# Interleaving wide and narrow score units within a query chunk of causal attention

**Profiler page.** How to read it: one execution, slowest core, us unless ns; L and a number is a source line. 1 busy time by engine, 2 the same in 40 slices (tenths; PEclk the granted TensorE clock), 3 DMA queues, 4 the chain that set the end, 5 groups by cost and what they waited for, 6 DMA issues and landing times.

```text
span 1302.9 us, 21540 instructions
## 1 busy us (share of the span) xinstructions
PE 1212.4 (93%) x6356; PEld 614.7 (47%) x6356; DVE 986.7 (76%) x1265; ACT 746.6 (57%) x924; POOL 277.6 (21%) x363
## 2 busy tenths in 40 slices
PE   6999789999999999999999996999999999999997
PEld 5777423333333333379777772333333333333985
DVE  4876277878878878887878663878878878888774
ACT  3434167777767777751343423767777777777322
POOL 3151112222132122111011321122132123122110
PEclk9999889999999999999999997999999999999999
DMA  7044914164263351110210457063253353411201
GB/s 261 2 181 147 138 59 81 36 115 52 62 113 42 74 93 54 33 51 33 70 64 1 176 124 159 1 116 47 68 100 48 81 83 56 91 33 33 51 33 65
DMA packets 43302, 101.93 MB, mean 78 GB/s; under 512 B 10272, under 2 KB 18592, under 8 KB 36512
## 3 DMA queue, kind: packets, MB, share of 16 engines
q1 hardware_dynamic: 43232, 101.09, 34.2%
HBM read 58.87 MB, written 25.43 MB: 65 GB/s over the span
## 4 chain that ended last, share of the span: by engine, by line
PE 66%; DVE 14%; issue 7%; ACT 7%; POOL 3%; DMA 2%; DVEq 0%; ACTq 0%; POOLq 0%; SPq 0%
PE pc L549 31%; PE pa L536 7%; PE pd L487 6%; DVE acc L1128 6%; ACT probs L784 6%; PE pb L536 5%; PE pd L558 2%; PE pc L661 2%; PE pd L475 2%; PE pc L461 2%; PE pb L452 2%; PE pb L506 2%; POOL probs L880 1%; PE pc L506 1%; DVE stats L915 1%
## 5 line engine op out<-in xcount | busy, mean ns | idle before, releaser
L1128 DVE TENSOR_TENSOR acc<-acc,probs 128x1024 f32<-128x1024 f32 (+2 forms) x528 | 554.7, 1051 | 101.9 <-POOL probs L880 51.9
L549 PE MATMUL pc<-probs,vb 128*64 128x512 f32 (+3 forms) x2560 | 549.7, 549 | 6.4 <-POOL probs L880 3.5
L784 ACT ACTIVATE probs<-pa 128x1024 f32<-128x1024 f32 x320 | 300.9, 940 | 268.6 <-PE pa L536 239.4
L880 POOL TENSOR_SCALAR_AFFINE_SELECT probs<-probs 128x256 f32<-128x256 f32 x256 | 191.7, 765 | 664.7 <-ACT probs L784 662.5
L549 PEld LDWEIGHTS pc<-probs,vb 128*64 128x64 f32 x2560 | 155.6, 137 | 261.7 <-issue 185.4
L784 ACT ACTIVATE probs<-pb 128x1024 f32<-128x1024 f32 (+1 forms) x320 | 273.2, 854 | 0.0
L536 PE MATMUL pa<-qs,ks 49*128 49x512 f32 (+1 forms) x640 | 154.9, 481 | 25.1 <-ACT probs L784 10.6
L536 PEld LDWEIGHTS pa<-qs,ks 49*128 49x128 f32 x640 | 60.6, 186 | 238.5 <-ACT probs L784 169.2
L536 PE MATMUL pb<-qs,ks 49*128 49x512 f32 (+2 forms) x640 | 120.5, 373 | 30.2 <-ACT probs L784 29.4
L1123 DVE TENSOR_TENSOR acc<-probs,probs 128x1024 f32<-128x1024 f32 x48 | 58.7, 1223 | 48.1 <-ACT probs L784 48.1
L536 PEld LDWEIGHTS pb<-qs,ks 49*128 49x128 f32 x640 | 61.6, 189 | 49.5 <-ACT probs L784 49.5
(11 more groups left out here) (133 smaller groups left out, 1388.3 us busy)
## 6 DMA issues: line engine op xcount, KB each, us to landing
vb<-slots SPq DMA_DIRECT2D x16, 1024.0 KB, 11.3
rden<-rden_scratch SPq DMA_DIRECT2D x32, 512.0 KB, 6.0
qs<-qk_scratch SPq DMA_DIRECT2D x96, 128.0 KB
ks<-qk_scratch SPq DMA_DIRECT2D x96, 128.0 KB
qk_scratch<-q_parts SPq DMA_DIRECT2D x8, 1024.0 KB, 4.1
qk_scratch<-k_parts SPq DMA_DIRECT2D x8, 1024.0 KB, 4.2
x_sb<-in_x SPq DMA_DIRECT2D x8, 512.0 KB, 3.6
out<-x_sb SPq DMA_DIRECT2D x8, 512.0 KB, 2.9
```

Of the source, the lines that this page charges most:

```text
L549: last = mm(pc[h * LAT:(h + 1) * LAT, c % 2, off:], vb[par][:, j, h * LAT:(h + 1) * LAT], probs[u % NP_BUF][:, h, off:], start=u in FIRST, ...
L784: A(probs[u % NP_BUF][:, :, off:], scores[u % 2][:, :, off:], ACT.Exp, scale=SCALE).then_inc(exped, 1)
L880: g.affine_select(out=tile, in_=tile, compare_op=ALU.is_ge, fill=0.0, base=0, pattern=[[0, 2], [1, P]], channel_multiplier=-1).then_inc(ma ...
L1128: v.tensor_tensor(a, a, probs[u % NP_BUF][:, :, off:], ALU.add).then_inc(summed, 1)
```

**Starting point.**

| what | before |
|---|---|
| time, median of 3 runs (lowest to highest) | 1303.02 us (1302.91 to 1304.62) |
| the profiled execution: its own time | 1304.65 us |
| its span in the trace | 1302.9 us |
| TensorE matmul busy | 1212.4 us, 93% |
| TensorE weight load busy | 614.7 us, 47% |
| VectorE busy | 986.7 us, 76% |
| ScalarE busy | 746.6 us, 57% |
| GpSimd busy | 277.6 us, 21% |
| mean granted TensorE clock | 0.986 |
| chain that ended last, by engine | TensorE 66%, VectorE 14%, issue 7%, ScalarE 7%, GpSimd 3%, DMA 2% |

**Task.**

```python
q = (x @ Wq + bq).reshape(Bv, Tv, N_HEAD, HEAD_DIM)
k = (x @ Wk + bk).reshape(Bv, Tv, N_HEAD, LATENT)
v = (x @ Wv + bv).reshape(Bv, Tv, N_HEAD, LATENT)
qc = jnp.einsum('bthd,dl->bthl', q, Wc)
att = jnp.einsum('bthl,bshl->bhts', qc, k) * SCALE
att = jnp.where(causal[None, None], att, -jnp.inf)
att = jax.nn.softmax(att, axis=-1)
y = jnp.einsum('bhts,bshl->bthl', att, v).reshape(Bv, Tv, N_HEAD * LATENT)
return y @ Wo + bo
...
x = x + 0.5 * _L0_ffn_ref(_layernorm(x, axis=-1), ...)
x = x + _L0_attn_ref(_layernorm(x, axis=-1), ...)
x = x + 0.5 * _L0_ffn_ref(_layernorm(x, axis=-1), ...)
```

**Modification.** The order of units within a chunk is written out as a string. An "f" is the next plain unit, a digit i is the diagonal unit that leaves out the first 128 x i queries. The number of units and the work of each engine on one unit stay, and so do the group of two, the four buffers and the waits. The first unit of a chunk is still 512 wide. A chunk's first two units are added jointly where the second of them is 512 wide (`JOINT`); otherwise VectorE copies the first one into `acc` and adds the second.

```diff
+    ORDER = ('0321', 'f312ff0f', 'f23ff0ff1fff', 'ffffffff3f2ff10f')
     UNITS = []
     for c in range(NCH):
-        UNITS += [(c, j, 0, False) for j in range(BPC * c)]
-        UNITS += [(c, BPC * c + i, P * i, True) for i in range(BPC)]
+        before = iter(range(BPC * c))
+        UNITS += [(c, next(before), 0, False) if i == "f" else (c, BPC * c + int(i), P * int(i), True) for i in ORDER[c]]
     NU = len(UNITS)
     FIRST = [u for u in range(NU) if u == 0 or UNITS[u - 1][0] != UNITS[u][0]]
     LAST = [u for u in range(NU) if u == NU - 1 or UNITS[u + 1][0] != UNITS[u][0]]
+    JOINT = [u + 1 for u in FIRST if UNITS[u + 1][2] == 0]
     DIAG = [sum(UNITS[v][3] for v in range(u)) for u in range(NU)]
...
                             if u in FIRST:
                                 dve.wait_ge(den_made, n * GROUPS + (c // 2 + 1))
-                                if diag:
+                                if u + 1 not in JOINT:
                                     v.tensor_copy(acc[c][:], probs[u % NP_BUF][:]).then_inc(summed, 1)
-                            elif u - 1 in FIRST and c > 0:
+                            elif u in JOINT:
                                 v.tensor_tensor(acc[c][:], probs[(u - 1) % NP_BUF][:], probs[u % NP_BUF][:],
                                                 ALU.add).then_inc(summed, 2)
```

**Outcome.** The edit saved 1.7% of the run time.

| what | before | after |
|---|---|---|
| time, median (lowest to highest) | 1302.97 us (1302.55 to 1304.62) | 1280.51 us (1279.49 to 1282.32) |
| ratio, 95% interval | | 0.9827 (0.981 to 0.9844) |
| span of the profiled execution | 1302.9 us | 1279.5 us |
| VectorE busy | 986.7 us, 76% | 1009.6 us, 79% |
| ScalarE busy | 746.6 us, 57% | 756.0 us, 59% |

The kernel is 1.7% faster, by 22.5 us. The forecast was 1255 us with a range of 1241 to 1277, so under half of the forecast gain came.

A forecast was written before the change was run, and what follows sets the result against it. TensorE was taken to set the attention loop's pace. Winning 3.1 us of waits per pair over 16 pairs gives 50 us, and the loop's end costs up to 2 us: 1303 - 50 + 2 = 1255 us, range 1241 to 1277.

The forecast's parts named there:

- the cover of ScalarE's exponentials: Attention loop: a wide unit beside nearly every narrow one gives each group at least about 1.24 us of cover, against 0.87.
- about 46.2 us of work for a pair of heads: TensorE per pair: plain groups 30.4, diagonal units 13.8, denominator steps 2.0 us; the other 4.1 of 50.34 us are waits.
- 3.1 was forecast for each pair: Attention loop: of about 4.1 us of TensorE waits per pair, 3.1 us are won, 50 us over 16 pairs.
- VectorE pays off the path: Second and third chunk: two more copies of 0.864 us per pair, which VectorE at 76% busy should hold.
- the 1.0 us of waits left per pair: Attention loop: TensorE waits of about 4.1 us per pair were to shrink to 1.0 us under the new order.
- The wide last unit at the loop's end: End of the attention loop: a wide last unit costs 1 to 2 us over both batches.
- The rival: Inside a chunk: VectorE limits through in-order mask waits; nothing won, copies add 28 us, 1331 us; chance of slower 0.05.

**Why the forecast gain came only in part.**

**The main cause of the gain is the cover of ScalarE's exponentials, as forecast.** The prediction said that TensorE needs about 46.2 us of work for a pair of heads, that the rest of the 50.3 us was waits where narrow units stood together, and that mixing wide and narrow units removes most of them. The first pair shows that almost alone: from one denominator step to the same step of the next pair it takes 46.74 us after the change and 50.09 us before, 3.35 us saved where 3.1 was forecast for each pair. In it TensorE records one wait, of 0.23 us. TensorE was busy 46.51 us of this stretch after the change and 47.64 us before, so 2.2 us of the saving was idle time and 1.1 us was busy time that the prediction counted among the waits.

**The main cause of the shortfall is a new wait of VectorE for a DMA round trip, on top of its extra work.** In a middle pair the new order saves 0.96 us (50.34 to 49.38 us), not 3.1; over the six stretches that follow the first pair's in the first batch entry it saves 1.1 us on average (50.24 to 49.10 us). VectorE takes the reciprocal of the previous pair's denominators, which go to memory and back by DMA, and scales that pair's output by it. The faster units bring it there 10.99 us after the queue issues the 1 MB load that stands ahead of the denominators, where it was 13.79 us, while the load that brings them back goes out 11.57 us after that issue, where it was 11.03 us. So VectorE waits 2.29 us for the denominators and 1.12 us for the reciprocals, where before it waited 0 and 0.28 us. With the reciprocal (0.35 us) and the two scalings (1.23 and 1.22 us) that takes 6.2 us of VectorE's time in the stretch, and after it the adds follow one another without a gap to the end of the pair, so VectorE cannot catch up there. The exponentials then wait for buffers that VectorE has not read (one of them 1.80 us), and TensorE for the exponentials. With the same work later in VectorE's program, where it waits for no transfer, the kernel took 1261.94 us: 18.6 of the 25.5 us by which 1280.51 us misses the forecast.

**It is the sum that counts.** VectorE's stops and extra work in a middle pair, added up from its timeline, stand beside the pair's time:

| variant of the changed kernel | waits + reciprocal + scalings on VectorE | us of one middle pair | time, us |
|---|---|---|---|
| as it is | 3.41 + 0.35 + 2.45 = 6.2 | 49.38 | 1280.51 |
| values loaded behind the round trip | 1.51 + 0.35 + 2.45 = 4.3 | 47.93 | 1264.34 |
| scalings cut to 64 columns | 3.04 + 0.35 + 0.45 = 3.8 | 47.16 | 1257.75 |
| reciprocal and scalings later in the program | 0 + 0.35 + 2.65 = 3.0 | 47.42 | 1261.94 |
| the first pair of a batch entry | 0 | 46.74 | |

The pairs of a run are not all alike: over the same six stretches the mean is 49.10 us as it is, 48.08 us with the values loaded late (47.3 to 50.0), 47.25 us with the scalings cut and 47.42 us with the work later. Taking away either the waits or most of the scalings brings back most of the loss, so neither is too much by itself. From 6.2 to 4.3 us on VectorE the pair gains 1.45 us; below about 4 us the pair's time hardly follows it any more. That the buffers set this bound fits the exponential's wait for VectorE, but no run changed the number of buffers.

**The step of the prediction that failed** is that VectorE pays off the path, since at 76% busy it should hold two more copies per pair. In the first pair, which has the two copies but neither the transfer nor the work tied to it, it held them: that pair runs at 46.74 us. In the middle pairs the copies (0.69 to 0.89 us each) come on top of the rest, and VectorE has no idle time ahead of them; no run took them out, so their share of the loss is not shown. The 76% is a mean over the whole span, and it does not show that VectorE's program, which runs in order, holds three steps tied to a transfer that does not get faster with the units. The term mis-sized by this is the 1.0 us of waits left per pair: it measured 49.38 - 46.2 = 3.2 us (2.9 us on the average of the six stretches). With the waits moved out of the way it is 47.42 - 46.2 = 1.2 us, and the kernel takes 1261.94 us, within 7 us of the forecast. The wide last unit at the loop's end, put at 1 to 2 us over both batch entries, cost about that: TensorE's wait there for VectorE's last adds went from 1.3 to 2.9 us in all.

**The rival** of the prediction was that VectorE becomes the limit through waits for masks inside a chunk, with 1331 us. VectorE did become the limit in a part of each pair, but through a DMA, and its waits for masks fell (from 51.9 to 35.4 us in all before its adds).

**The transfer.** The denominators' stores, 8 KB each, are issued 0.69 us behind a 1 MB load on the same queue; in the kernel before it was 0.68 us. After the change the queue waited 112.0 us over 16 pairs for these stores to complete, 7.0 us each; with the large load moved behind the round trip it was 77.6 us, 4.8 us each, and VectorE's wait for the denominators fell from 27.0 to 0.6 us. The Trainium skill, page "DMA: Bandwidth & Descriptors", section "Queues, rings and completion order", says that each DMA engine takes up descriptors in the order of its ring, and that a transfer's completion signal lands only after all earlier writes of that engine. The trace agrees: the load that waits for the stores goes out 11.57 us after the 1 MB load was issued, and such a 1 MB load takes 11.2 us to land (median of 16).

**What stays open.** Middle pairs stay 0.4 to 0.7 us above the first pair even where VectorE has no wait or little work beyond the adds. With the reciprocal and scalings later in the program, TensorE waits 0.35 us for ScalarE in the last chunk, which the first pair does not; the rest was not followed up. These runs, at 1257.75 us and above, also stay above the forecast of 1255 us.

**What to carry to other kernels.**

When a reorder makes an engine's stretch faster, list every step in each in-order program that depends on something that does not get faster, a transfer above all, and look at how much earlier than needed it arrives: here VectorE already waited 0.28 us for one of the two transfers before, so little was in hand. An engine's mean busy share says little about it; VectorE had 6.2 us idle in a pair of 49.38 us (43.15 us busy) and still set the pace of its last chunk. And a run's own exceptions, such as the first and the last turn of a loop, are experiments already made: here the first pair showed what the change is worth without the transfer and the work tied to it, and the last one that the work alone brings no wait of TensorE before its end.

**What the runs showed of the hardware.**

A small transfer issued behind a large one on the same queue is held up by it: with the new order of units the queue waited 7.0 us on average for the 8 KB stores of the denominators behind the 1 MB load, and 4.8 us where that load came later; with the old order it was 4.8 and 2.9 us (76.9 and 46.6 us over 16 pairs). Moving the large load away gains nothing as long as nobody waits for the small one: with the old order, where VectorE waited 0.2 us in all for the denominators, the late load made the kernel take 1.0021 times as long (1.0007 to 1.0035).
